# Four more head pairs of a fused attention kernel worked through in two column parts, with a new order of work

## The chip, the cores and the metric

The kernel runs on all 8 cores of one Trainium2 chip. Each core works alone: cores 0 to 3 share the first sequence, cores 4 to 7 the second. The metric is the device time of one execution in microseconds (us), that of the slowest core, median of 3 runs.

The engines go by the short names of the profile: PE is TensorE, PEld its weight load, ACT is ScalarE, DVE is VectorE, POOL is GpSimd, SP is SyncE, whose queue starts most transfers. PSUM has 8 banks, which the matmuls write and the other engines read.

## The reference

The input is x of 2 sequences x 1024 tokens x 128. Cut to what matters:

```python
# first block, on a = layernorm(x)
scores = (a Wq + bq)(a Wk + bk)^T / sqrt(128), causal; top 8 of each row kept; softmax
x = x + (attn (a Wv + bv)) Wo + bo
# second block, on z = layernorm(x)
h = rms(z, n1_w)
q, k = rms(heads(h wq^T), qn_w), rms(heads(h wk^T), kn_w)      # 16 heads of width 8
attn = softmax(causal(q k^T / sqrt(8)));  ao = heads(attn v) wo^T, first 32 columns zero
y = z + ao
xf = rms(y, n2_w)
weights = the top 2 of softmax(xf gate^T), renormed
moe = sum over 4 experts of weight * expert(xf)                # gelu and silu networks, 256 wide
x = x + y + moe (first 32 columns zero)
```

## The kernel before

Each core computes all 1024 rows of the first block for its sequence, in 8 tiles of 128 tokens, and then answers for 256 tokens of its own (every fourth token of the sequence: 32 of each tile). For these it runs the second block's attention against all keys, and the experts. Keys and values of the second block are made in 4 groups g of 2 tiles.

**Items.** The whole program is a list of small items, each named kind.number. A string SCHEDULE (line 167) lists them all; each engine walks the list and issues the items that are its own, so the string sets the order on every engine. For PE items, "@b" gives the PSUM bank. Nothing else decides the order. An engine works strictly in its order and waits on semaphores; before a PE item, `bank_free` waits until whatever last used its bank (and the next one, for an item that takes two) has been read.

The items of which the change and the prediction speak:

- `keyT`, `qT` (PE) turn keys and queries; `takeK`, `takeQ` (ACT) copy them out of PSUM. `kq`, `takekq`, `rms` (DVE), `seed` (ACT), `kn`, `r1`, `hi`, `mid`, `lo`, `more` make the normed keys and queries ahead of them. `rms.12` is DVE's L895, the first to wait for `seed.2` (ACT L764, L766).
- `m` (PE L1245, L1247): the scores of one or several head pairs of a group of queries, 64 rows x up to 1024 keys, in two banks. `mr` (DVE L923) takes each row's maximum. `most` (POOL L656, L658) writes the maxima into the queries, `qT2` (PE L1092) turns them, `takeQ2` (ACT L569) copies them. `m` and `mr` come in 22 units; 0 to 5 serve the queries of the first 128 own tokens, 6 to 9 and 14 to 17 those of group 2 (768 keys), 10 to 13 and 18 to 21 those of group 3 (1024 keys).
- `s2` (PE L1261, on the diagonal L1266), `e2` (ACT L795), `v2` (PE L1276): the second attention, in steps. A step is one half of the own tokens (hf, 0 or 1), four head pairs (quad, 0 or 1), one block of 128 keys (kb) and a range of columns. `s2` makes the scores, 8 matmuls with 128 keys down and the queries across, in two banks; `e2` takes the exponential into one of 4 buffers of `pt`; `v2` multiplies with the values, 4 matmuls of which the trace shows two passes each, into one bank for each quad of each half.
- `sums`, `inverse`, `heads` (DVE L945, L949, L956), `back`, `aoT`, `proj`, `xfT`, `gate` (PE L1085, L1288, L1294) close the attention; `hb` and `down` (PE L1309, L1319), `act` (ACT L814 to L818), `out` (DVE L1076) are the experts. ACT loads the table for gelu (L810) after the last `e2`.

**Steps before.** `steps()` (line 106) makes 30. The first half has 4 for each quad, 256, 192, 128 and 64 columns wide. The second half's quad 0 has 8: five of 256 columns, then 192, 128 and 64. Its quad 1 is done in two parts: columns 0 to 127 with 6 steps, columns 128 to 255 with 8. Part one needs only the queries of group 2, part two those of group 3; a step of full width needs both:

```python
wait_sides(pe, "takeQ2", 4 * hf + 2 * quad + (1 if c0 + wdt > P else 0))
```

A column of a step is half a column of each matmul: a step of 256 columns moves 128 columns through each of its 8 `s2` matmuls and 256 through each `v2` matmul, and its `e2` is of 128 x 1024 elements; a step of 128 has 64, 128 and 128 x 512.

The units `mr.6` to `mr.9` stand before `most.4`, `qT2.4`, `takeQ2.4` (quad 0, group 2), `mr.10` to `mr.13` before number 5 (quad 0, group 3), `mr.14` to `mr.17` before number 6 and `mr.18` to `mr.21` before number 7.

Of the kernel before, what the change touches and what calls it, by code (L numbers as in the profile page):

```python
# [164 lines left out]


SCHEDULE = """
pads.0 pads.1 pads.2 values.0 pads.3 takefold.0 ln.0 ln.1 takeX.0 idle.0@3 agg.0 root.0 root.1 takeq.0 fold.0@2 idle.1@1 idle.2@4 xT.0@2 ln.2 ln.3
fold.1@3 q.0@2 agg.1 takefold.1 takeX.1 takeq.1 exp.0 xT.1@5 exp.1 xn.0 xn.1 xn.2 xn.3 scores.0@2 scores.1@6 root.2 q.1@1 takevo.0 vo.0@3 takeX.2 ln.4
ln.5 ln.6 scores.2@0 ln.7 takeT.0 exp.2 agg.2 takeT.1 top.0 takeq.2 xT.2@4 negm.0 negm.1 negm.2 exp.3 choose.0 scores.3@2 exp.4 turn.0@7 turn.1@6  # L170
takeT.2 top.1 q.2@5 choose.1 takeT.3 av.0@0 av.1@6 exp.5 takevo.1 xn.4 xn.5 xn.6 xn.7 takeT.4 select.0 scores.4@4 turn.2@7 scores.5@0 turn.3@6 top.2
select.1 choose.2 bias.0 takez.0 top.3 negm.3 negm.4 scores.6@2 choose.3 vo.1@6 av.2@4 av.3@7 turn.4@5 rden.0 negm.5 select.2 rden.1 x1.0 bias.1 x1.1
scores.7@0 zT.0@6 takeT.5 stats.0 select.3 top.4 turn.5@4 stats.1 choose.4 kq.0@7 av.4@5 av.5@6 top.5 z.0 select.4 choose.5 top.6 rden.2 zT.1@0
turn.6@1 select.5 zc.0 kq.1@0 choose.6 rden.3 x1.2 x1.3 turn.7@3 exp.6 exp.7 stats.2 stats.3 zroot.0 takekq.0 takez.1 top.7 z.1 av.6@1 takeT.6
choose.7 v.0@2 v.1@3 idle.3@2 zT.2@2 zc.1 av.7@0 kq.2@5 qT.0@6 keyT.0@1 keyT.1@5 seed.0 select.6 select.7 v.2@3 keyT.2@2 keyT.3@4 takekq.1 rms.0 m.0@5
qT.1@2 zT.3@7 rden.4 rden.5 rms.1 x1.4 x1.5 takeT.7 stats.4 stats.5 rms.2 m.1@2 m.2@0 z.2 seed.1 takeV.0 hi.0 kq.3@5 moreh.0 mid.0 takez.2 v.3@7 m.3@3
m.4@6 rms.3 rms.4 qT2.0@5 negm.6 qT2.1@1 keyT.4@2 keyT.5@0 s2.0@4 negm.7 rms.5 rms.6 hi.1 kn.0 rms.7 m.5@2 qT.2@0 takeV.1 zroot.1 s2.1@6 s2.2@0 nqk.0
m.6@4 m.7@2 mid.1 s2.3@6 zroot.2 rms.8 rms.9 v2.0@1 takekq.2 v2.1 v2.2 v2.3 m.8@5 qT.3@4 r1.0 lo.0 more.0 rden.6 r1.1 rden.7 moreh.1 takeK.0 x1.6 x1.7
stats.6 stats.7 keyT.6@0 keyT.7@7 rms.10 m.9@2 more.1 takeQ.0 rms.11 qT2.2@1 qT2.3@4 m.10@6 s2.4@0 m.11@4 s2.5@2 z.3 rms.12 m.12@6 rms.13 rms.14
s2.6@0 s2.7@2 seed.2 zc.2 zc.3 takeK.1 takeK.2 takeV.2 takeK.3 m.13@4 m.14@0 kn.1 mr.0 qT2.4@2 m.15@6 v2.4@2 v2.5 r1.2 m.16@3 takeQ.1 mr.1 mr.2  # L180
qT2.5@1 v2.6 v2.7 rms.15 more.2 s2.8@5 rms.16 m.17@0 back.0@4 mr.3 s2.9@2 m.18@5 m.19@0 s2.10@2 v2.8@7 s2.11@5 hi.2 lo.1 v2.9 takez.3 m.20@2 qT2.6@1
rms.17 rms.18 mid.2 rms.19 mr.4 mr.5 moreh.2 r1.3 moreh.3 s2.12@5 back.1@4 takekq.3 m.21@0 s2.13@2 s2.14@5 v2.10 v2.11 v2.12 takeV.3 seed.3 mr.6
more.3 takeQ2.0 takeQ2.1 s2.15@0 s2.16@5 sums.0 s2.17@3 takeK.4 takeK.5 v2.13 e2.0 takeQ.2 v2.14 v2.15 mr.7 mr.8 mr.9 mr.10 mr.11 mr.12 mr.13 mr.14
mr.15 mr.16 sums.1 mr.17 inverse.0 heads.0 mr.18 mr.19 hi.3 e2.1 e2.2 s2.18@5 s2.19@1 mid.3 e2.3 takeQ.3 y.0 y.1 zroot.3 mr.20 mr.21 inverse.1 heads.1
takeK.6 takeK.7 v2.16@0 v2.17 qT2.7@7 y.2 takeQ2.2 takeQ2.3 e2.4 e2.5 e2.6 e2.7 aoT.0@3 takeQ2.4 takeQ2.5 s2.20@4 s2.21@6 s2.22@1 sums.2 e2.8 e2.9
e2.10 e2.11 v2.18 v2.19 v2.20 takeQ2.6 s2.23@5 e2.12 e2.13 e2.14 proj.0@7 x2.0 x2.1 x2.2 base.0 e2.15 e2.16 e2.17 e2.18 s2.24@1 s2.25@3 sums.3 v2.21
e2.19 v2.22 v2.23 logits.0 logits.1 logits.2 s2.26@5 s2.27@1 takeQ2.7 v2.24 v2.25 takeA.0 e2.20 e2.21 e2.22 e2.23 e2.24 inverse.2 logits.3 logits.4
s2.28@3 inverse.3 xfT.0@7 s2.29@5 v2.26 v2.27 v2.28 v2.29 e2.25 e2.26 e2.27 gate.0@7 e2.28 heads.2 heads.3 weights.0 win.0 back.2@5 hb.0@1 hb.1@4
back.3@0 win.1 win.2 hb.2@6 hb.3@7 hb.4@3 aoT.1@1 e2.29 weights.1 hb.5@0 hb.6@2 proj.1@1 takeF.0 hb.7@6 hb.8@5 act.0 act.1 act.2 gtanh.0 hb.9@7
hb.10@3 hb.11@6 silu.0 silu.1 act.3 kn.2 hb.12@4 x2.3 hb.13@1 hb.14@5 takeA.1 act.4 act.5 act.6 act.7 down.0@3 act.8 weights.2 x2.4 weights.3 base.1  # L190
win.3 xfT.1@6 win.4 weights.4 weights.5 x2.5 glu.0 glu.1 weights.6 weights.7 weights.8 act.9 act.10 act.11 act.12 out.0 out.1 lo.2 down.1@0 down.2@1
logits.5 logits.6 logits.7 act.13 takeF.1 act.14 act.15 act.16 hb.15@4 hb.16@2 gate.1@3 hb.17@6 hb.18@4 hb.19@7 logits.8 logits.9 win.5 win.6 silu.2
out.2 weights.9 weights.10 win.7 win.8 win.9 out.3 hb.20@6 hb.21@5 weights.11 down.3@2 weights.12 weights.13 silu.3 weights.14 weights.15 weights.16
hb.22@6 hb.23@4 most.0 most.1 act.17 kn.3 weights.17 glu.2 glu.3 lower.0 hb.24@0 hb.25@1 act.18 act.19 hb.26@4 lo.3 act.20 most.2 most.3 hb.27@7
gtanh.1 act.21 act.22 act.23 hb.28@6 act.24 act.25 out.4 out.5 most.4 most.5 most.6 most.7 root.3 root.4 root.5 out.6 out.7 hb.29@0 down.4@3 down.5@2
down.6@1 down.7@7 act.26 act.27 act.28 act.29
"""


# [1200 lines left out]
```

## Time and profile before

| what | value |
|---|---|
| median of 3 runs | 99.27 us (99.17 to 100.26) |
| the profiled execution's own time | 99.27 us |
| its span, slowest core (core 2) | 97.4 us |
| spans of all cores | 96.8 to 97.4 us |
| granted TensorE clock, mean by core | 0.996 to 1.000 |
| busy: PE, DVE, ACT, POOL | 91.7, 79.8, 64.9, 30.5 us |

The profile is of one execution, on its slowest core, timed from that core's first instruction to its last. 1.9 us of the own time lie outside the span. The ends of matmuls are modelled, so PE's busy share says less than the starts of its rows: where the next row starts as soon as the columns of the last have gone through, PE did not wait. A row of the timeline merges like neighbours ("x16").

### The profile page before, as it was taken

Reading aid. Unit: us, or ns where it says so; the run is one execution under the profiler, and the core shown is the slowest. Engines: PE = TensorE matmul, PEld = TensorE weight load, DVE = VectorE, ACT = ScalarE, POOL = GpSimd, SP = SyncE. Lnnn points to the kernel's source line nnn. Section 1 sums busy time; section 2 is a strip of 40 time slices with the busy share of each in tenths; the row PEclk is TensorE's granted clock in tenths of the full one; section 3 lists DMA queues with packets and bytes.
Section 4 is the critical chain, followed back from the end, with each engine's and each line's share of the span. In section 5 each row is a group of like instructions: output and inputs, shape, how many; then the busy total and the mean of one; then the engine's idle time right before and its main releaser. Section 6 shows DMA issues by size and latency. Waiting matters only on the chain.

```text
span 97.4 us, 3270 instructions; the slowest of 8 cores (96.8 to 97.4 us)
## 1 busy us (share of the span) xinstructions
PE 91.7 (94%) x1266; PEld 71.2 (73%) x1266; DVE 79.8 (82%) x265; ACT 64.9 (67%) x157; POOL 30.5 (31%) x83
## 2 busy tenths in 40 slices
...
DMA packets 2384, 4.19 MB, mean 43 GB/s; under 512 B 320, under 2 KB 1856, under 8 KB 2368
## 3 DMA queue, kind: packets, MB, share of 16 engines
...
q10 hardware_dynamic: 432, 0.34, 1.2%
...
q14 instruction: 6, 0.05, 0.2%
...
## 4 chain that ended last, share of the span: by engine, by line
PE 46%; DVE 27%; POOL 9%; issue 6%; ACT 5%; DMA 4%; DVEq 0%; POOLq 0%; ACTq 0%
PE ps L1309 9%; PE ps L1276 8%; DVE mx L923 7%; PE ps L1245 6%; PE ps L1261 5%; DVE m L843 5%; PE ps L1319 4%; DMA xs<-in_x 4%; DVE repl L849 3%; DVE psel L857 3%; PE ps L1085 3%; PE ps L1222 2%; PE ps L1247 2%; DVE tmp L498 2%; ACT kst L548 2%
## 5 line engine op out<-in xcount | busy, mean ns | idle before, releaser
L923 DVE TENSOR_REDUCE mx<-ps 128x1 f32<-128x768 f32 (+3 forms) x22 | 23.7, 1118 | 0.4 <-PE ps L1247 0.3
L795 ACT ACTIVATE pt<-ps 128x512 f32<-128x512 f32 (+3 forms) x30 | 19.1, 686 | 3.2 <-PE ps L1266 1.5
L1245 PE MATMUL ps<-kst,qst 64*64 64x512 bf16 (+1 forms) x96 | 13.5, 349 | 0.0
L1276 PE MATMUL ps<-pt,vg 128*32 128x128 f32 (+3 forms) x240 | 10.3, 299 | 0.0
L1176 PE MATMUL ps<-xT,qT 128*128 128x512 f32 (+3 forms) x24 | 9.2, 498 | 0.4 <-ACT qT L724 0.3
L1191 PE MATMUL ps<-vo,pselT 128*128 128x129 f32 x72 | 9.0, 277 | 0.0
L1191 PEld LDWEIGHTS ps<-vo,pselT 128*128 128x128 f32 x72 | 8.5, 191 | 0.8 <-ACT prob L737 0.6
L1261 PEld LDWEIGHTS ps<-qst,kst 64*128 64x128 bf16 x240 | 5.4, 94 | 4.6 <-issue 1.4
L737 ACT ACTIVATE prob<-ps,negm 128x128 f32<-128x128 f32 (+7 forms) x8 | 5.8, 741 | 4.2 <-DVE repl L849 3.8
L1261 PE MATMUL ps<-qst,kst 64*128 64x64 bf16 (+3 forms) x240 | 8.4, 196 | 0.2
L1247 PE MATMUL ps<-cst,identb 64*64 64x256 bf16 x64 | 8.4, 269 | 0.0
L818 ACT ACTIVATE hid<-ps 128x128 f32<-128x128 f32 x22 | 5.7, 277 | 2.3 <-PE ps L1309 2.3
L1276 PEld LDWEIGHTS ps<-pt,vg 128*32 128x32 f32 x240 | 5.9, 109 | 1.9 <-ACT qst L569 0.2
L656 POOL CAST pad<-mx 128x8 bf16<-128x8 f32 x8 | 1.7, 218 | 15.3 <-DVE mx L923 15.3
L1245 PEld LDWEIGHTS ps<-kst,qst 64*64 64x64 bf16 x96 | 4.2, 105 | 3.1 <-issue 0.5
L843 DVE MAX8 m<-ps 128x8 f32<-128x128 f32 (+7 forms) x8 | 6.0, 755 | 0.4 <-PE ps L1178 0.4
L744 ACT COPY pselT<-ps 128x128 f32<-128x128 f32 (+7 forms) x8 | 5.0, 641 | 1.9 <-PE ps L1184 1.8
L849 DVE MATCH_REPLACE8 repl<-m,ps 128x128 f32<-128x128 f32 (+7 forms) x8 | 6.0, 747 | 0.0
L648 POOL TENSOR_SCALAR negm<-m 128x1 f32<-128x1 f32 x8 | 2.9, 359 | 9.9 <-DVE m L843 9.6
L857 DVE SCALAR_TENSOR_TENSOR psel<-repl,prob 128x128 f32<-128x128 f32 (+7 forms) x8 | 5.9, 749 | 0.0
L1176 PEld LDWEIGHTS ps<-xT,qT 128*128 128x128 f32 x24 | 3.9, 190 | 2.7 <-issue 1.9
L1137 PE MATMUL ps<-idle 128*128 128x128 bf16 x48 | 4.6, 275 | 1.1 <-DVE idle L823 1.0
(171 smaller groups left out, 211.1 us busy)
## 6 DMA issues: line engine op xcount, KB each, us to landing
...
```

Source lines behind the costliest of these rows:

```text
L795: nc.scalar.activation(pt[:, n % NPT, :, :, 0:wdt], two("s2", n, 2 * CH).rearrange("p (a n q) -> p a n q", a=2, n=4)[:, :, :, 0:wdt], ACT. ...
L843: v.max(m8[:, n, :], two("scores", n, P * (n + 1))).then_inc(topped, 1)
L849: v.match_replace(out=repl[:, n % 2, 0:wdt], in_to_replace=m8[:, n, :], in_values=two("scores", n, wdt), imm_value=MARK).then_inc(chosen, 1)
L857: v.scalar_tensor_tensor(out=psel[:, n % 2, 0:wdt], in0=repl[:, n % 2, 0:wdt], scalar=MARK, in1=prob[:, n % 2, 0:wdt], op0=ALU.is_equal, o ...
L923: v.tensor_reduce(mx[:, g, p:p + np_], two("m", n, np_ * keys).rearrange("p (n k) -> p n k", n=np_), AX_X, ALU.max, negate=True).then_inc( ...
L1176: last = mm(bank[:, 0:wdt], qT[:, n * P:(n + 1) * P], xT[:, k0:k0 + wdt], start=True, stop=not diag)
L1191: last = mm(bank_of(what, n)[:, 0:D + 1], pselT[:, n % 2, kb * P:(kb + 1) * P], vo[:, kb, :], start=(kb == 0), stop=(kb == n))
L1245: last = mm(both[rr, at:at + wdt], stack(g)[rr, p + i, :], kst[rr, p + i, k0:k0 + wdt], start=True, stop=not diag)
L1247: last = mm(both[rr, at + wdt - 2 * P:at + wdt], identb[rr, rr], mask_q[rr], start=False, stop=True)
L1261: last = mm(banks[:, a, i, 0:half], kst[rr, p, kb * P:(kb + 1) * P], ql, start=(i == 0), stop=not diag, skip_group_check=True)
L1276: last = mm(bank[32 * i:32 * i + 32, :, at:at + half], vg[:, kb, 4 * quad + i, :], pt[:, n % NPT, :, i, 0:half], start=first, stop=final)
L1309: last = mm(bank_of(what, n)[:, 0:P], wt, rr, start=(q == 0), stop=(q == nr - 1))
```

## The change

In `steps()` the second half's quad 0 is now also done in two parts, of 6 and 8 steps, as quad 1 is: 36 steps in place of 30. The steps of quad 0 are 8 to 21, those of quad 1 22 to 35. The string SCHEDULE is another one, with all items of all engines in a new order and new banks (29 lines of it before, 30 now; the diff below shows one of each). No other line differs; all lines below the string stand one further down.

```diff
@@ steps()
-            apart = (hf, quad) == (OT - 1, 1)
+            apart = hf == OT - 1
@@ SCHEDULE
-takeT.2 top.1 q.2@5 choose.1 takeT.3 av.0@0 av.1@6 exp.5 takevo.1 xn.4 xn.5 xn.6 xn.7 takeT.4 select.0 scores.4@4 turn.2@7 scores.5@0 turn.3@6 top.2
...
+mr.16 mr.17 mr.18 e2.5 e2.6 e2.7 e2.8 e2.9 e2.10 e2.11 e2.12 s2.6@4 s2.7@2 y.0 y.1 mr.19 takeQ2.5 inverse.0 m.14@6 kn.2 pads.3 e2.13 e2.14 m.15@4
```

The first place is PE between the units `m.16` and `m.18`, in the middle of the second attention. L1245 and L1247 are `m`, L1261 and L1266 `s2`, L1276 `v2`, L1092 `qT2`, L1085 `back`. Before, from `m.16` on:

```order
L1245 MATMUL ps<-kst,qst 64x512 x2
L1245 MATMUL ps<-kst,qst 64x256 x2
L1247 MATMUL ps<-cst,identb 64x256 x2
L1092 MATMUL ps<-identb,pad 64x64 x8
L1276 MATMUL ps<-pt,vg 32x2x64 x4
L1276 MATMUL ps<-pt,vg 32x2x32 x4
L1261 MATMUL ps<-qst,kst 128x128 x8
L1245 MATMUL ps<-kst,qst 64x512 x2
L1245 MATMUL ps<-kst,qst 64x256 x2
L1247 MATMUL ps<-cst,identb 64x256 x2
L1085 MATMUL ps<-ident,avs 128x128 x2
```

In the changed kernel, from `s2.10` and `s2.11` behind `m.16` to `m.17` (`m` is now L1246 and L1248, `s2` L1262 and L1267, `v2` L1277, `qT2` L1093):

```order
L1262 MATMUL ps<-qst,kst 128x64 x16
L1277 MATMUL ps<-pt,vg 32x2x64 x8
L1262 MATMUL ps<-qst,kst 128x64 x8
L1267 MATMUL ps<-cst 128x4x32 x2
L1262 MATMUL ps<-qst,kst 128x32 x8
L1267 MATMUL ps<-cst 128x4x32 x2
L1093 MATMUL ps<-identb,pad 64x64 x8
L1246 MATMUL ps<-kst,qst 64x512 x2
L1246 MATMUL ps<-kst,qst 64x256 x2
L1248 MATMUL ps<-cst,identb 64x256 x2
```

Between `m.16` and `m.17` one step stood, `s2.8`; now four `s2` and two `v2` stand there, and `qT2.5` has moved from right behind `m.16` to right ahead of `m.17`. In the new string these are m.16@0 s2.10@3 s2.11@5 v2.8@7 v2.9 s2.12@2 s2.13@0 qT2.5@4 m.17@5.

The second place is ACT between `takekq.2` and the third `seed`. L760 and L761 are `takekq`, L548 is `takeK`, L562 `takeQ`, L764 and L766 `seed`. Before:

```order
L760 ACTIVATE sq<-ps 128x384
L761 COPY kq<-ps 128x384
L548 COPY kst<-ps 128x8x64
L562 COPY qst<-ps 128x8x32
L764 ACTIVATE logs<-val 128x48
L766 ACTIVATE inv<-logs 128x48
```

In the changed kernel (each line one further down):

```order
L761 ACTIVATE sq<-ps 128x384
L762 COPY kq<-ps 128x384
L549 COPY kst<-ps 128x8x64 x2
L563 COPY qst<-ps 128x8x32
L765 ACTIVATE logs<-val 128x48
L767 ACTIVATE inv<-logs 128x48
```

A second copy of keys, `takeK.1`, now stands ahead of `seed.2`; before it stood behind it.

## Rows read from the trace of the kernel before

**Rows 1.** The page: busy time by engine.
```profile
PE 91.7 (94%) x1266; PEld 71.2 (73%) x1266; DVE 79.8 (82%) x265; ACT 64.9 (67%) x157; POOL 30.5 (31%) x83
```
**Rows 2.** Busy time by stretch: us, then each engine's busy us (instructions), clock.
```profile
57.00:64.00 7.00, 6.97 (x130) 3.80 (x128) 7.00 (x8) 3.52 (x8) 0.90 (x4) 1.00 0.01 2
64.00:81.00 17.00, 16.94 (x422) 10.94 (x422) 10.17 (x26) 14.49 (x26) 2.35 (x7) 1.00 0.01 4
81.00:95.00 14.00, 14.00 (x132) 13.57 (x124) 11.18 (x71) 9.21 (x35) 0.61 (x1) 1.00 0.03 7
```
**Rows 3.** Timeline of DVE: start us, us, engine, instruction, [idle before].
```profile
36.86 0.43 DVE L522 TENSOR_TENSOR pad<-kq,pad 128x256 bf16<-128x256 f32 x1 [0.58 <-ACT pad L773]
41.62 0.21 DVE L895 TENSOR_TENSOR scr<-inv 128x48 f32<-128x48 f32 x1 [0.50 <-ACT inv L766]
...
64.78 0.41 DVE L945 COPY avs<-ps 128x256 f32<-128x256 f32 x1
65.12 0.95 DVE L923 TENSOR_REDUCE mx<-ps 128x1 f32<-128x768 f32 x1
...
70.94 1.22 DVE L923 TENSOR_REDUCE mx<-ps 128x1 f32<-128x1024 f32 x1 [0.31 <-PE ps L1247]
```
**Rows 4.** Timeline of PE, 56 to 82 us, same columns.
```profile
56.10 0.51 PE L1245 MATMUL ps<-kst,qst 64*64 64x512 bf16 x4
...
64.06 0.40 PE L1261 MATMUL ps<-qst,kst 64*128 64x128 bf16 x8
64.39 0.51 PE L1245 MATMUL ps<-kst,qst 64*64 64x512 bf16 x4
...
67.74 0.40 PE L1261 MATMUL ps<-qst,kst 64*128 64x128 bf16 x8
68.06 0.64 PE L1276 MATMUL ps<-pt,vg 128*32 128x256 f32 x8
68.64 0.62 PE L1245 MATMUL ps<-kst,qst 64*64 64x512 bf16 x4
...
69.20 0.29 PE L1092 MATMUL ps<-identb,pad 64*64 64x64 bf16 x8
...
70.17 0.62 PE L1245 MATMUL ps<-kst,qst 64*64 64x512 bf16 x4
...
70.83 0.34 PE L1261 MATMUL ps<-qst,kst 64*128 64x96 bf16 x8
...
74.07 0.41 PE L1261 MATMUL ps<-qst,kst 64*128 64x64 bf16 x16
74.41 0.64 PE L1276 MATMUL ps<-pt,vg 128*32 128x128 f32 x16
74.98 0.31 PE L1092 MATMUL ps<-identb,pad 64*64 64x64 bf16 x8
...
81.14 0.39 PE L1294 MATMUL ps<-w,xfT 128*128 128x4 f32 x2
```
**Rows 5.** Timeline of ACT, 39 to 81 us, same columns.
```profile
39.58 0.47 ACT L761 COPY kq<-ps 128x384 f32<-128x384 f32 x1
40.17 0.58 ACT L548 COPY kst<-ps 128x512 f32<-128x512 f32 x1
...
64.50 1.02 ACT L795 ACTIVATE pt<-ps 128x1024 f32<-128x1024 f32 x1 [0.69 <-PE ps L1261]
...
75.87 4.86 ACT L795 ACTIVATE pt<-ps 128x512 f32<-128x512 f32 x10
```
**Rows 6.** Groups of ACT by shape, 57 to 81.2 us: count, busy us, mean ns.
```profile
L795 ACT ACTIVATE pt<-ps 128x512 f32<-128x512 f32 x14 | 7.6, 597 | 0.2
L795 ACT ACTIVATE pt<-ps 128x1024 f32<-128x1024 f32 x6 | 6.0, 1023 | 2.3 <-PE ps L1261 1.4 <-PE ps L1266 0.7
```
**Rows 7.** Timeline of POOL: the maxima `most.5` and `most.7`.
```profile
62.34 0.22 POOL L656 CAST pad<-mx 128x8 bf16<-128x8 f32 x1 [4.02 <-DVE mx L923]
...
72.23 0.22 POOL L656 CAST pad<-mx 128x8 bf16<-128x8 f32 x1 [5.57 <-DVE mx L923]
```

More of the change, by code:

```diff
@@ L167 @@
 SCHEDULE = """
-pads.0 pads.1 pads.2 values.0 pads.3 takefold.0 ln.0 ln.1 takeX.0 idle.0@3 agg.0 root.0 root.1 takeq.0 fold.0@2 idle.1@1 idle.2@4 xT.0@2 ln.2 ln.3
-fold.1@3 q.0@2 agg.1 takefold.1 takeX.1 takeq.1 exp.0 xT.1@5 exp.1 xn.0 xn.1 xn.2 xn.3 scores.0@2 scores.1@6 root.2 q.1@1 takevo.0 vo.0@3 takeX.2 ln.4
-ln.5 ln.6 scores.2@0 ln.7 takeT.0 exp.2 agg.2 takeT.1 top.0 takeq.2 xT.2@4 negm.0 negm.1 negm.2 exp.3 choose.0 scores.3@2 exp.4 turn.0@7 turn.1@6
-takeT.2 top.1 q.2@5 choose.1 takeT.3 av.0@0 av.1@6 exp.5 takevo.1 xn.4 xn.5 xn.6 xn.7 takeT.4 select.0 scores.4@4 turn.2@7 scores.5@0 turn.3@6 top.2
@@ L172 @@
[L172 to L195, printed above, removed]
@@ L196 @@
-down.6@1 down.7@7 act.26 act.27 act.28 act.29
+pads.0 pads.1 idle.0@5 idle.1@6 ln.0 ln.1 takefold.0 values.0 takeX.0 takefold.1 agg.0 pads.2 takeq.0 takeX.1 takeq.1 exp.0 exp.1 takevo.0 takeX.2
+takeT.0 takeT.1 exp.2 fold.0@2 ln.2 ln.3 agg.1 idle.2@7 xT.0@1 xn.0 xn.1 takeq.2 xn.2 xn.3 fold.1@2 ln.4 ln.5 ln.6 ln.7 root.0 root.1 exp.3 exp.4
+takeT.2 takeT.3 q.0@6 xT.1@0 scores.0@6 scores.1@2 takevo.1 q.1@0 root.2 vo.0@4 scores.2@1 xT.2@0 scores.3@3 agg.2 negm.0 negm.1 negm.2 top.0
+turn.0@0 turn.1@4 choose.0 q.2@5 av.0@2 av.1@7 bias.0 top.1 choose.1 xn.4 xn.5 xn.6 xn.7 exp.5 exp.6 select.0 top.2 select.1 choose.2 takez.0 takeT.4
@@ new lines @@
+negm.3 negm.4 top.3 scores.4@4 scores.5@0 bias.1 choose.3 takeT.5 takekq.0 rden.0 exp.7 select.2 turn.2@6 rden.1 x1.0 x1.1 takez.1 stats.0 takeT.6
+select.3 scores.6@2 top.4 seed.0 stats.1 choose.4 takekq.1 top.5 negm.5 z.0 zroot.0 negm.6 select.4 turn.3@4 top.6 nqk.0 takeT.7 rden.2 av.2@7 seed.1
+takeV.0 choose.5 choose.6 vo.1@5 av.3@6 scores.7@4 rden.3 zc.0 zT.0@0 negm.7 select.5 x1.2 x1.3 hi.0 turn.4@2 turn.5@0 moreh.0 kq.0@7 stats.2 stats.3
+mid.0 takez.2 hi.1 top.7 z.1 av.4@2 av.5@7 takeV.1 choose.7 zT.1@5 zc.1 mid.1 turn.6@0 kq.1@6 turn.7@3 select.6 select.7 rms.0 v.0@5 takekq.2 rden.4
```

21 lines of the change are left out of this document (added).

## The prediction

> **What bounds the kernel now.** I read the busy times first, then the stretches, then the timelines of the engines side by side. Over the span PE is busy 94%, DVE 82%, ACT 67% [rows 1], but PE's share is modelled, so it says little. The stretches say more [rows 2]: from 57 to 64 us PE and DVE are both full (6.97 and 7.00 us of 7) while ACT has 3.5 us of work; from 64 to 81 us DVE falls to 10.2 of 17 and ACT rises to 14.5; from 81 to 95 us PE is full alone with the experts. So three engines share the second attention, and the question is which of them a shift of work would help.
>
> The starts of PE's rows answer it. Take the step `s2.11` and its `v2.9`, 256 columns wide: `s2` starts at 67.74, `v2` at 68.06, the next item at 68.64 [rows 4], with nothing between. I went through all items of PE from `m.9` at 56.10 to `gate.0` at 81.14 in this manner: 25.04 us, in which like items take like times within 0.1 us. If each is counted at its undisturbed time they sum to about 24.4. Some 0.6 us are left for waits in the whole stretch. PE is thus the bound, or within half a microsecond of it, with DVE close behind: its last unit of maxima starts at 70.94 after a wait of 0.31 [rows 3], and `most.7` follows at 72.23 [rows 7]. Work that is moved earlier gains only what PE still waits for.
>
> **What the split costs on PE.** A wide step is 0.90 us (67.74 to 68.64) [rows 4]. Two narrow steps done as a couple, `s2 s2 v2 v2`, are 0.91 us: 74.07, 74.41, 74.98. So a split is nearly free if the halves run in couples: 5 x 0.01 = 0.05 us for the five wide steps, and about 0.1 us for the step of 192 columns, which becomes one of 128 and one of 64. The diagonal matmuls stay as many as they were. Sum 0.15 us.
>
> What is not free is the change of tile form. `m` of 1024 keys starts at 68.64 and `qT2`, of the same 64*64 form, at 69.20: 0.56 us. `m.21` starts at 70.17 and `s2`, of form 64*128, at 70.83: 0.66 us [rows 4]. The columns are the same, so a change of form costs 0.10 us. The Trainium skill (TensorEngine Tiling (Array Packing), Key Properties) states that a change of tiling mode drains the engine, and here the trace agrees, with 0.10 us. I counted the changes of form in both orders from `m.9` to `gate.0`, taking `m`, `qT2`, `qT` as one form, `s2`, `v2`, and the 128*128 items as the others: 43 before, 50 now. Seven more make 0.7 us. With the 0.15 the undisturbed PE work of the stretch grows by 0.85 us.
>
> Another rule of the same page (Instruction Overhead) speaks against the change more strongly: about 60 cycles for each matmul. The change adds 6 steps of 8 `s2` matmuls and 8 `v2` passes, 96 in all, and 60 cycles at 2.4 GHz are 25 ns, so by it the sum would gain 2.4 us. The trace disagrees: two steps' 16 `s2` matmuls take 0.34 us, 21 ns each with their columns and the change of form in it.
>
> **What it costs on ACT.** One `e2` of 128x1024 is 1023 ns, two of 128x512 are 2 x 597 = 1194 ns [rows 6]. Five times 171 ns, and about the same for the 192 one, is 1.0 us more. The Trainium skill (ScalarE: Activation LUTs, Rules for kernel authors) budgets about 0.3 us for each ACTIVATE besides its elements, which would be 1.8 us; the trace shows less. This is cover, not path: ACT has 2.5 us free between 64 and 81, and 3.5 between 57 and 64 [rows 2]. I take nothing for it. If that cover were gone it would be the whole 1.0.
>
> **What moves earlier, and what is then late.** The first narrow steps need only the maxima of group 2, so `s2.8` no longer waits for `takeQ2.5`. Before it starts at 64.06 [rows 4]. But in the new order it uses bank 0, which `m.13` held, and so waits for `mr.13`, whose end releases `most.5` at 62.34 [rows 7]. It can start at about 62.3, that is 1.7 us earlier, and ACT's `e2.8`, at 64.50 before [rows 5], with it.
>
> The price stands a little further on. `m.17` now uses banks 5 and 6, behind `s2.11`, and stands behind `s2.10`, `s2.11`, `v2.8`, `v2.9`, `s2.12`, `s2.13` and `qT2.5`. `s2.10` uses bank 3, which held the first half's sums: free when DVE's copy `sums.1` is done. DVE does it one unit of maxima (0.86) earlier than before (64.78) [rows 3], so it ends at about 64.3. From there, at undisturbed times: `s2.10`, `s2.11` 0.34, `v2.8`, `v2.9` 0.57, `s2.12`, `s2.13` 0.4, `qT2.5` 0.12, `m.17` 0.5 (64.39 to its successor was 0.55) [rows 4], and 0.2 for two signals: 66.4. `mr.17` started at 65.12 [rows 3]. So DVE, which waited nowhere here, stalls 1.3 us, and all that is behind it on DVE is late: `mr.18` to `mr.21`, then `heads.0`. With `m.18` behind `e2.14` and `m.20` behind `e2.18` by their banks I put the end of `mr.21` at 74.0 to 74.4 instead of 72.1. Who waits for that: `most.7`, then `qT2.7` on PE. Before, `qT2.7` started at 74.98 [rows 4], 2.2 us after the maxima were there, because PE had a backlog. That slack of 2.2 us is what covers the stall. In the new order PE reaches `qT2.7` at about 75.9 by its own work, so the cover just holds. Behind `takeQ2.7` ACT again has ten `e2` of the narrow sort, 4.86 us as before [rows 5]. Net of the stall and the earlier start I come to 0.3 us more waiting on PE than before; the bounds are -0.6 (all waits of the stretch gone) and +1.3 (the stall uncovered).
>
> **Upstream.** ACT now does `takeK.1` ahead of `seed.2`. `takekq.2` starts its second half at 39.58, a copy like `takeK.1` takes 0.58 us (that at 40.17) [rows 5], and DVE already waits 0.50 us for that seed at 41.62 [rows 3]. Part is made good, since two row sums that waited 0.58 us at 36.86 [rows 3] for ACT are now covered by other DVE work; what the order puts behind it waits for `takekq.2` all the same. I take 0.25 us, bounds 0 and 0.8.
>
> **Behind 81 us** both orders issue the same experts' items nearly in the same sequence, 14 us of full PE [rows 2]. I take 0.
>
> **Sum.** 0.85 + 0.3 + 0.25 = 1.4 us. The profiled execution's own time, 99.27 us, is also the median of the runs shown; so 100.7 us. A difference under 1% (1.0 us) can hardly be told from none in this kernel.
>
> **The rivals.**
>
> A. The halves fill the gaps. If PE is not the bound between 57 and 81, its rows being close only because they were queued, then the earlier start counts. For it: ACT waits on PE for 2.3 us ahead of its wide exponentials [rows 6], DVE's last unit waits 0.31, and `s2.8` could start 1.7 us earlier. Against it: 0.6 us of waits in 25 us of PE. Its place is `qT2.7`: if that starts before 74.98, by as much as the gate is earlier. The point from which it decides is when more than 0.85 us of PE waits go. Price -1.0 us (the 1.7 less the added PE work of 0.7 to 0.85): 98.3 us.
>
> B. The split is neutral. Drains fall together with waits that are there anyway, the stall is covered, `seed.2` is not late: +0.2 us, 99.5 us. For it: couples cost 0.91 against 0.90, 0.6 us of waits are there to absorb. Against it: seven more changes of form on a full engine.
>
> C. The stall on DVE is not covered. `mr.21` ends 2.2 us late or more, upstream adds its 0.8, and `qT2.7` waits for `most.7`. Price: 0.85 + 1.3 + 0.8 = 3.0 us, 102.2 us. For it: PE and DVE are both full from 57 to 64 [rows 2], so each waits for the other once one is late. Against it: 2.2 us of slack at the end of the chain.
>
> **How the numbers follow.** The forecast 0.48, C 0.18, B 0.22, A 0.12. The forecast's own range is 99.9 to 101.5 (bounds of the waits, halved). The whole range leaves out a tenth at each end: 98.6 (past most of A) to 102.1 (most of C). Faster by over 1% (under 98.3) is most of A, 0.10. Within 1% is B, the rest of A and the low edge of the forecast, 0.30. Slower is the rest, 0.60.
>
> **What would show it.** In the changed profile: `gate.0` at 82.2 to 82.8 instead of 81.14; the same 14 us behind it; DVE idle ahead of L924 for over 1 us in sum between 63 and 72, against 0.31; the last unit of maxima ending near 74; couples of narrow steps at 0.91 us. L896's wait for ACT near 42 us grows to 0.7 or more. The prediction is wrong if `gate.0` starts by 81.2, or if PE's starts between 57 and 81 sum to no more than before in spite of seven more changes of form; then the queue of PE was hiding waits.

## The result, and the profile after

The changed kernel takes 100.41 us (median of 4 runs, 100.27 to 100.42), the kernel before 99.33 us beside it (4 runs, 99.17 to 100.26). The ratio is 1.0107, with a 95% interval of 1.0067 to 1.0147: 1.1 us slower. The forecast was 100.7 us. Core 0 is the slowest, with a span of 98.5 us at a granted clock of 1.000, so the difference lies inside the span.

The page first: the busy times by engine, which answer to [rows 1], and of the costliest groups those of DVE's maxima and ACT's exponentials.

```profile
PE 93.1 (95%) x1362; PEld 73.2 (74%) x1362; DVE 79.7 (81%) x265; ACT 65.9 (67%) x163; POOL 30.5 (31%) x83
...
L924 DVE TENSOR_REDUCE mx<-ps 128x1 f32<-128x768 f32 (+3 forms) x22 | 23.9, 1120 | 3.1 <-PE ps L1248 2.9
L796 ACT ACTIVATE pt<-ps 128x512 f32<-128x512 f32 (+3 forms) x36 | 19.9, 598 | 6.7 <-PE ps L1262 3.3
```

PE has 96 matmuls more (6 steps of 16) and ACT 6 exponentials more. DVE does the same work as before but now stands idle for 3.1 us ahead of its maxima, where it was 0.4 us. The largest new idle time on the page is thus on DVE, and the rest of this document is on why it is not the cause.

The timeline of PE shows the stretch (the answer to [rows 4]).

```profile
56.27 0.51 PE L1246 MATMUL ps<-kst,qst 64*64 64x512 bf16 x4
...
58.66 0.29 PE L1093 MATMUL ps<-identb,pad 64*64 64x64 bf16 x8
59.10 0.62 PE L1246 MATMUL ps<-kst,qst 64*64 64x512 bf16 x4 [0.15 <-DVE mx L924]
...
62.92 0.29 PE L1262 MATMUL ps<-qst,kst 64*128 64x64 bf16 x8
...
66.30 0.49 PE L1246 MATMUL ps<-kst,qst 64*64 64x512 bf16 x4
66.63 0.27 PE L1248 MATMUL ps<-cst,identb 64*64 64x256 bf16 x2
66.83 0.43 PE L1277 MATMUL ps<-pt,vg 128*32 128x128 f32 x8
67.19 0.41 PE L1262 MATMUL ps<-qst,kst 64*128 64x64 bf16 x16
67.53 0.65 PE L1277 MATMUL ps<-pt,vg 128*32 128x128 f32 x16
68.17 0.62 PE L1246 MATMUL ps<-kst,qst 64*64 64x512 bf16 x4
...
76.39 0.31 PE L1093 MATMUL ps<-identb,pad 64*64 64x64 bf16 x8
...
82.63 0.39 PE L1295 MATMUL ps<-w,xfT 128*128 128x4 f32 x2
```

`m.9` starts at 56.27 (56.10 before), `s2.8` at 62.92 (64.06), `m.17` at 66.30 (64.39), `qT2.7` at 76.39 (74.98), `gate.0` at 82.63 (81.14). From `m.9` to `gate.0` that is 26.36 us where it was 25.04. Almost nowhere does PE wait: the row at 59.10, `m.12`, is the worst.

And the timeline of DVE (the answer to [rows 3]):

```profile
41.88 0.21 DVE L896 TENSOR_TENSOR scr<-inv 128x48 f32<-128x48 f32 x1 [0.65 <-ACT inv L767]
...
64.82 0.96 DVE L924 TENSOR_REDUCE mx<-ps 128x1 f32<-128x768 f32 x1 [0.32 <-PE ps L1248]
66.94 0.96 DVE L924 TENSOR_REDUCE mx<-ps 128x1 f32<-128x768 f32 x1 [1.16 <-PE ps L1248]
68.94 1.23 DVE L924 TENSOR_REDUCE mx<-ps 128x1 f32<-128x1024 f32 x1 [1.04 <-PE ps L1248]
...
72.35 2.35 DVE L924 TENSOR_REDUCE mx<-ps 128x1 f32<-128x1024 f32 x2
```

The stall forecast ahead of `mr.17` is there, 1.16 us, and a second one of 1.04 us ahead of `mr.18`. The last maxima end at 74.70.

Since PE hardly waits, the starts of its items cut a run into pieces that can be compared. Behind `m.0` they repeat from core to core within 0.02 us, but for one or two pieces of e5, e7, e8 and e11, which spread over 0.05 to 0.2 us; the piece ahead of `m.0` spreads over 0.1 to 1.0 us. All runs of this case in that cut, medians over the eight cores of the profiled execution, in us (worked out from the starts of the first matmul of `xT.0`, `m.0`, `m.9`, `gate.0` and `down.7`):

| kernel | time, median | xT.0 to m.0 | m.0 to m.9 | m.9 to gate.0 | gate.0 to down.7 | sum |
|---|---|---|---|---|---|---|
| before | 99.2 to 99.3 | 35.50 | 14.05 | 25.03 | 13.31 | 87.89 |
| changed | 100.41 | 35.51 | 14.21 | 26.36 | 12.97 | 89.05 |
| e1_forms | 99.91 | 35.51 | 14.05 | 25.75 | 13.29 | 88.60 |
| e2_twice | 100.02 | 35.51 | 14.05 | 26.12 | 13.09 | 88.77 |
| e3_old_ahead | 101.11 | 35.49 | 14.05 | 26.36 | 12.97 | 88.87 |
| e4_seed | 99.63 | 35.50 | 14.43 | 25.03 | 13.29 | 88.25 |
| e5_m17_twice | 100.36 | 35.50 | 14.21 | 26.36 | 12.97 | 89.04 |
| e6_m19_twice | 101.43 | 35.52 | 14.21 | 27.41 | 12.97 | 90.11 |
| e7_new_order_30 | 101.36 | 36.66 | 14.71 | 24.85 | 13.41 | 89.63 |
| e8_new_order_36 | 103.18 | 37.08 | 14.46 | 26.17 | 13.09 | 90.80 |
| e9_behind_30 | 98.75 | 35.52 | 14.05 | 25.79 | 12.08 | 87.44 |
| e10_behind_36 | 100.99 | 35.50 | 14.05 | 24.41 | 14.96 | 88.92 |
| e11_new_ahead_30 | 99.66 | 35.51 | 14.33 | 25.24 | 13.29 | 88.37 |
| e12_old_ahead_again | 100.87 | 35.48 | 14.05 | 26.36 | 12.98 | 88.87 |

The change adds 0.16 us ahead of `m.9`, 1.33 us from there to `gate.0`, and gives back 0.34 us in the experts: 1.16 us on PE, 1.08 us between the medians. Counting each item of the stretch at the undisturbed time of its like (as in the prediction), the PE work itself goes from 24.22 to 25.06 us, 0.84 us more, and the waits from 0.81 to 1.30 us. Only the 1.33 us are read directly; how they divide depends on which row counts as undisturbed. With the shortest time that an item takes in any run between the same forms ahead and behind, the work is 24.55 and 25.46 us, 0.91 more, and the waits are 0.48 and 0.90. The last two pieces are read together where experts' items stand ahead of `gate.0`, as in e9 and e10.

### The profile page after: what moved, and what is told of

It reads as the page before. It is cut to its first block, busy times and chain, and to the rows that moved or that the text cites. A ratio compares the mean times of both kernels' runs of the same rounds, so it can differ in the third digit from the quotient of the medians.

```text
span 98.5 us, 3479 instructions; the slowest of 8 cores (97.7 to 98.5 us)
## 1 busy us (share of the span) xinstructions
PE 93.1 (95%) x1362; PEld 73.2 (74%) x1362; DVE 79.7 (81%) x265; ACT 65.9 (67%) x163; POOL 30.5 (31%) x83
## 4 chain that ended last, share of the span: by engine, by line
PE 54%; DVE 18%; POOL 9%; issue 6%; ACT 6%; DMA 3%; DVEq 0%; ACTq 0%; POOLq 0%
PE ps L1277 10%; PE ps L1310 9%; PE ps L1246 8%; PE ps L1262 6%; DVE m L844 4%; DVE psel L858 4%; PE ps L1223 4%; PE ps L1320 4%; DMA xs<-in_x 3%; PE ps L1086 3%; PE ps L1248 3%; DVE repl L850 3%; ACT pt L796 3%; PE ps L1093 2%; DVE mx L924 2%
## 5 line engine op out<-in xcount | busy, mean ns | idle before, releaser
L796 ACT ACTIVATE pt<-ps 128x512 f32<-128x512 f32 (+3 forms) x36 | 19.9, 598 | 6.7 <-PE ps L1262 3.3
L1246 PE MATMUL ps<-kst,qst 64*64 64x512 bf16 (+1 forms) x96 | 13.5, 348 | 0.5 <-DVE mx L924 0.5
L1277 PE MATMUL ps<-pt,vg 128*32 128x128 f32 (+3 forms) x288 | 11.2, 278 | 0.1
L1262 PEld LDWEIGHTS ps<-qst,kst 64*128 64x128 bf16 x288 | 6.0, 94 | 4.7 <-issue 1.3
L1262 PE MATMUL ps<-qst,kst 64*128 64x64 bf16 (+3 forms) x288 | 9.0, 191 | 0.0
L1248 PE MATMUL ps<-cst,identb 64*64 64x256 bf16 x64 | 8.4, 269 | 0.0
L1277 PEld LDWEIGHTS ps<-pt,vg 128*32 128x32 f32 x288 | 6.9, 109 | 1.9 <-issue 0.6
L1246 PEld LDWEIGHTS ps<-kst,qst 64*64 64x64 bf16 x96 | 4.1, 105 | 3.3 <-DVE mx L924 0.8
L1138 PE MATMUL ps<-idle 128*128 128x128 bf16 x48 | 5.1, 291 | 1.0 <-DVE idle L824 1.0
```

The lines of the kernel that those rows point to most:

```text
L796: nc.scalar.activation(pt[:, n % NPT, :, :, 0:wdt], two("s2", n, 2 * CH).rearrange("p (a n q) -> p a n q", a=2, n=4)[:, :, :, 0:wdt], ACT. ...
L1246: last = mm(both[rr, at:at + wdt], stack(g)[rr, p + i, :], kst[rr, p + i, k0:k0 + wdt], start=True, stop=not diag)
L1248: last = mm(both[rr, at + wdt - 2 * P:at + wdt], identb[rr, rr], mask_q[rr], start=False, stop=True)
L1262: last = mm(banks[:, a, i, 0:half], kst[rr, p, kb * P:(kb + 1) * P], ql, start=(i == 0), stop=not diag, skip_group_check=True)
L1277: last = mm(bank[32 * i:32 * i + 32, :, at:at + half], vg[:, kb, 4 * quad + i, :], pt[:, n % NPT, :, i, 0:half], start=first, stop=final)
```

## The experiments

The theory after these profiles: PE is the bound; more work in seven changes of tile form is most of the loss, the order upstream a little, and DVE's stalls are slack. The rival: DVE, last in the chain of maxima, makes PE late.

**One: changes of form alone.** The kernel before with some of its `v2` and `s2` items exchanged behind `m.21`, so that 49 changes of form stand in the stretch in place of 43. No item is added. PE's items from there to `qT2.7`:

```
-v2.10 v2.11 v2.12 s2.15@0 s2.16@5 s2.17@3 v2.13 v2.14 v2.15 s2.18@5 s2.19@1 v2.16@0 v2.17
+v2.10 v2.11 s2.15@0 v2.12 s2.16@5 v2.14 v2.13 s2.17@3 v2.15 s2.18@5 v2.16@0 s2.19@1 v2.17
```

> The kernel before with the same 30 steps, banks and instructions; on PE alone s2.15, v2.13 and v2.14, and s2.19 change places with their neighbours, so that couples of steps are broken up and the tile form changes 49 times in the stretch m.9 to gate.0 instead of 43. Theory (PE is full there and each change costs 0.10 us): gate.0 at 81.7 instead of 81.14, time 99.9 us. Rival (the drains fall into waits that are there anyway, as in the second attention's last third ACT sets the pace): gate.0 within 0.1 us of 81.14, time 99.3 us.

Measured: 99.91 us (6 runs), ratio 1.0086 [1.0057, 1.0116]; `m.9` to `gate.0` 25.75 us, 0.72 us more. The timeline of PE in this run:

```profile
72.63 0.64 PE L1276 MATMUL ps<-pt,vg 128*32 128x256 f32 x8
73.20 0.29 PE L1261 MATMUL ps<-qst,kst 64*128 64x64 bf16 x8
73.42 0.75 PE L1276 MATMUL ps<-pt,vg 128*32 128x128 f32 x16
74.10 0.29 PE L1261 MATMUL ps<-qst,kst 64*128 64x64 bf16 x8
74.32 0.32 PE L1276 MATMUL ps<-pt,vg 128*32 128x64 f32 x8
74.58 0.29 PE L1261 MATMUL ps<-qst,kst 64*128 64x64 bf16 x8
74.80 0.43 PE L1276 MATMUL ps<-pt,vg 128*32 128x128 f32 x8
```

No row has a wait in brackets, and from `qT2.7` on every item of PE starts 0.67 to 0.72 us later than before. Six changes between the forms of `s2` and `v2`, 0.72 us: 0.12 us each where PE is full. The forecast of this run's time is met, and its rival, drains that fall into waits, is not. The Trainium skill (TensorEngine Tiling (Array Packing), Key Properties) says that a change of tiling mode drains the engine, and this is its price here.

**Two: one unit of maxima twice, before.** DVE takes the maxima of `m.18` a second time, into a tile that nothing reads.

```diff
+                    if n in (18,):
+                        v.tensor_reduce(spare[:, p:p + np_], two("m", n, np_ * keys).rearrange("p (n k) -> p n k", n=np_), AX_X, ALU.max, negate=True)
```

> The kernel before, with the maximum of unit 18 taken twice (1.13 us more on DVE, the extra result goes to a tile that nothing reads). Theory of the prediction (2.2 us of slack between the last maxima and qT2.7 cover a late DVE): the last maxima end at 73.2, gate.0 stays at 81.14 within 0.1, time 99.3 us. Rival (the late maxima also free banks late: s2.13 stands in the banks of m.20, s2.15 in those of m.21): s2.13 and s2.15 wait, gate.0 0.8 to 1.1 us later, time 100.1 to 100.4 us.

Measured: 100.02 us, ratio 1.0083 [1.0068, 1.0097]; the stretch 26.12 us, 1.09 us more. The timeline of PE:

```profile
66.88 0.40 PE L1264 MATMUL ps<-qst,kst 64*128 64x128 bf16 x8
67.21 0.64 PE L1279 MATMUL ps<-pt,vg 128*32 128x256 f32 x8
68.86 0.40 PE L1264 MATMUL ps<-qst,kst 64*128 64x128 bf16 x8 [1.01 <-DVE mx L926]
```

The row at 68.86 is `s2.11`. It writes bank 5, which `m.18` held, and `mr.18` is a unit late. The rival of this run named `s2.13` and `s2.15` as the items that would wait; the mechanism was the rival's, the place was an earlier one. So the time is lost long ahead of `qT2.7`, at the first step that wants the bank, and the 2.2 us that `qT2.7` had in hand behind the last maxima cover none of it. The prediction's reason for its small stall term has fallen here.

**Three and twelve: the order upstream, from the other side.** The changed kernel behind `m.9` (36 steps), ahead of it order and banks of the kernel before.

> The changed kernel, but with the order and banks of the kernel before ahead of m.9 (on the other engines ahead of the same place); from there on its own. Theory (the two parts add up): m.9 at 56.10 instead of 56.27, the stretch m.9 to gate.0 again 26.36 us, gate.0 at 82.46, time 100.2 us. Rival (the stretch lives on what its own lead-in hands over): m.9 at 56.10 but gate.0 at 82.6 or later, time 100.4 or more.

Measured: 101.11 us (6 runs), higher than the changed kernel, though the trace says 88.87 us to `down.7` against 89.05 us, and no core's span is over 98.5 us. The cut is plain: 14.05 us ahead of `m.9`, as in the kernel before, and 26.36 us behind it, as in the changed one. The upstream order costs the changed kernel 0.16 us, and nothing of it reaches into the stretch. But four of the six executions lie at 101.05 to 101.22 us, the other two at 100.22 and 100.35 us. So the same kernel was run again:

> The changed kernel's 36 steps behind m.9 and the order of before ahead of it, the same file as run e3_old_ahead. There four executions of six took 101.05 to 101.22 us and two 100.22 and 100.35, with core spans of 97.5 to 98.5 us in all. If the higher time belongs to that kernel (theory) it comes back in most executions here; if it was that launch (rival) all executions are at 100.2 to 100.35 us, ratio 1.010. The trace should be that of e3 in either case: m.9 to gate.0 26.36 us.

Measured: 100.87 us (4 runs: 100.88, 100.19, 101.20, 100.87). It belongs to this kernel. The time of an execution less the span of its slowest core is 2.0 to 2.9 us in the first six and 2.6, 1.8, 2.8 and 2.5 us here; with the other kernels it is 1.7 to 2.0 us, but for one execution of e10 at 2.3. What passes outside the spans, the trace can't show. That stays open; for the question at hand the trace of the two runs serves, and their times don't.

**Four: the late seed alone.** The kernel before with `takeK.1` ahead of `seed.2` on ACT, as in the changed kernel. ACT's items:

```
-takeK.0 takeQ.0 seed.2 takeK.1 takeK.2
+takeK.0 takeQ.0 takeK.1 seed.2 takeK.2
```

> The kernel before with one item moved: on ACT the copy takeK.1 stands ahead of seed.2 instead of behind it, as in the changed kernel. Theory of the prediction (this is what upstream costs): DVE's wait for the seed at 41.6 us grows from 0.50 by about a copy, to 0.9 or 1.0, m.9 and gate.0 come 0.25 to 0.45 us later, time 99.5 to 99.8 us. Rival (PE has work enough ahead, and zT.3 is not waited for): the wait grows but m.9 stays at 56.1 within 0.1, time 99.3 us.

Measured: 99.63 us, ratio 1.0037 [1.0022, 1.0052]; from `m.0` to `m.9` 14.43 us, 0.38 us more; the stretch unchanged. DVE's timeline:

```profile
42.18 0.21 DVE L895 TENSOR_TENSOR scr<-inv 128x48 f32<-128x48 f32 x1 [0.91 <-ACT inv L766]
```

The wait was 0.50 us before [rows 3], and is 0.65 us in the changed kernel. The price of the exchange is real, and in the changed kernel, where this piece is 0.16 us longer, the order around it makes more than half of that good.

**Five and six: is DVE's stall slack?** The changed kernel with one unit of maxima taken twice as in the second experiment: once `m.17`, between the two stalls; once `m.19`, behind them.

> The changed kernel with one more DVE instruction: the maxima of m.17 (768 columns, 0.96 us) are taken a second time, into a tile that nothing reads. Its place is just behind DVE's first stall of 1.16 us and just ahead of its second of 1.04 us. Theory: the stalls that the new order puts on DVE (1.16 + 1.04 us) are true slack, since PE is the bound and DVE only waits for input; work of 0.96 us put there is absorbed: gate.0 at the same distance from m.9 as in the changed kernel (26.36 us), time 100.4 us (ratio to the kernel before 1.011). Rival (DVE and PE wait for each other through the banks, so each us of DVE late costs PE one): stretch 27.3 us, time 101.3 us (1.021).

> The same edit at m.19 (1024 columns, 1.2 us), behind the stalls, where DVE has no idle time until the last maxima end. Theory: a unit of maxima that is late behind the stalls holds its two banks, and the steps and maxima that want them are late on PE by nearly the whole of it: m.9 to gate.0 about 27.4 us instead of 26.36, time 101.3 to 101.5 us (ratio 1.021 to 1.023). Rival, the one of the prediction (PE comes to qT2.7 well after the maxima, so lateness at the end of DVE's chain is covered): stretch 26.4 us, 100.4 us (1.011).

Measured: 100.36 us for `m.17`, ratio 1.0107 [1.0094, 1.0120], the stretch 26.36 us; and 101.43 us for `m.19`, ratio 1.0219 [1.0206, 1.0232], the stretch 27.41 us. DVE's timeline in the first:

```profile
67.03 0.96 DVE L926 TENSOR_REDUCE spare<-ps 128x1 f32<-128x768 f32 x1 [1.16 <-PE ps L1251]
67.90 0.95 DVE L927 TENSOR_REDUCE mx<-ps 128x1 f32<-128x768 f32 x1
69.02 1.22 DVE L927 TENSOR_REDUCE mx<-ps 128x1 f32<-128x1024 f32 x1 [0.18 <-PE ps L1251]
```

The extra 0.87 us come out of the second stall, which shrinks from 1.04 to 0.18 us, and nothing else moves. PE's timeline in the second:

```profile
71.57 0.62 PE L1249 MATMUL ps<-kst,qst 64*64 64x512 bf16 x4
72.03 0.27 PE L1251 MATMUL ps<-cst,identb 64*64 64x256 bf16 x2
73.13 0.62 PE L1249 MATMUL ps<-kst,qst 64*64 64x512 bf16 x4 [0.83 <-DVE mx L927]
```

This is `m.21`, which writes the banks that `m.19` held. So both are true of one kernel. After `m.17`, DVE had read the bank by 67.90 us in the changed kernel, and the next item that wants it, `s2.17`, started at 68.96: lateness of 0.87 us is free. After `m.19` the bank was read by about 71.95 us and `m.21` wanted it at 72.14: here nearly all of the lateness, 1.05 us, comes through.

**Seven and eight: new orders from the start.** For the 30 steps and for the 36 an order and banks for all engines, worked out with the durations of the traces.
PE's items from `zT.0` to `zT.2`, before and with the new 30:

```
-zT.0@6 turn.5@4 kq.0@7 av.4@5 av.5@6 zT.1@0 turn.6@1 kq.1@0 turn.7@3 av.6@1 v.0@2 v.1@3 idle.3@2 zT.2@2
+zT.0@3 turn.4@4 scores.7@1 v.0@3 idle.3@5 turn.5@5 kq.0@7 av.4@4 av.5@0 zT.1@1 turn.6@2 kq.1@5 turn.7@6 av.6@3 av.7@1 zT.2@0
```

> The kernel before with its 30 steps kept, and a new order and new banks on all engines, worked out with 0.12 us less PE work for each change of tile form that is saved (41 from m.9 to gate.0 instead of 43) and with the waits of the trace. Theory (an order alone can take out the waits that are left, the split can not): m.9 to gate.0 about 24.3 us instead of 25.03, and something ahead of m.9; time about 98.2 us, ratio 0.99. Rival (the order of before leaves nothing, its 0.6 us of waits being tied to others): 99.2 us, ratio 1.00 or above.

> The changed kernel's 36 steps, with order and banks worked out in the same manner as in the run with 30 steps (47 changes of form against 41 there, 50 in the changed kernel). Theory (the split itself costs some 0.9 to 1.0 us, in six changes of form, six more steps' waits and copies, in whatever order it is put): 0.9 to 1.0 us slower than the run with 30 steps, 99.1 to 99.3 us, ratio 1.000 to 1.002 to the kernel before and 1.1 us faster than the changed kernel. Rival (the cost was in the order that the change came with; in a good order the halves are free): the same time as the run with 30 steps within 0.2 us.

Measured: 101.36 us, ratio 1.0203 [1.0190, 1.0216], and 103.18 us, ratio 1.0404 [1.0369, 1.0440]. The first theory failed. The table says where: 1.2 and 1.6 us are lost ahead of `m.0`, another 0.7 and 0.4 us up to `m.9`. Behind it the 30 steps took 24.85 us (24.3 expected), the 36 took 26.17 us. From `m.9` to `down.7` the pair stands 1.00 us apart (38.26 and 39.26 us), as kernel before and changed kernel do (38.34 and 39.33 us). The times themselves differ by 1.8 us. The medians in the table account for 1.2 of it; the rest is the slowest core, since in the second run the cores spread over 36.9 to 38.0 us ahead of `m.0`, and the slowest has a span of 101.6 us where the median core has 100.6.

**Nine and ten: new orders behind `m.9` only.** All engines are left as in the kernel before up to there. The first and the last part of PE's items that differ, in the run with 30 steps:

```
-m.14@0 qT2.4@2 m.15@6 v2.4@2 v2.5 m.16@3 qT2.5@1 v2.6 v2.7 s2.8@5
+m.14@4 v2.4@0 v2.5 v2.6 v2.7 qT2.4@1 m.15@6 qT2.5@2 m.16@4 back.0@0 s2.8@1
...
-s2.29@5 v2.26 v2.27 v2.28 v2.29 gate.0@7 back.2@5 hb.0@1 hb.1@4 back.3@0 hb.2@6
+s2.29@1 xfT.0@7 v2.26 v2.27 v2.28 v2.29 back.2@7 hb.0@4 hb.1@2 back.3@0 gate.0@1 hb.2@3
```

> The kernel before, left as it is on every engine up to m.9, with a new order and banks behind it, for the same 30 steps. It is worked out with the durations and the signal delays refitted to all traces so far (the stretch from m.9 to gate.0 of five kernels within 0.15 us), and experts' items may stand among the last steps. Theory (the runs with orders new from the start lost it ahead of m.9; behind m.9 an order can still be bettered by some tenths): m.0 to m.9 14.05 us as before, m.9 to the last down.7 37.4 us instead of 38.34, time 98.3 us, ratio 0.991. Rival (what such a working-out promises is lost on the chip again, since the order of before leaves nothing): 99.2 us or more, ratio 1.000 or more.

> The same for the changed kernel's 36 steps: all engines up to m.9 as in the kernel before, order and banks new behind it. Theory (the split costs PE its changes of form and its added work in any order, and a good order can only take out waits): m.9 to down.7 38.3 us, that is 0.9 us more than the 30 steps of the other run, time 99.2 us, ratio 1.000, and 0.9 us slower than the run with 30 steps. Rival (the order the change came with is its whole cost): within 0.2 us of the run with 30 steps. Second rival (a good order is tied to the wide steps): over 1.3 us behind the run with 30 steps.

Measured: the 30 steps 98.75 us (12 runs), ratio 0.9951 [0.9926, 0.9976]: faster than both kernels, by half of what was expected. The 36 steps 100.99 us (6 runs), ratio 1.0168 [1.0122, 1.0215]; its executions spread from 100.29 to 101.55 us, and the profiled one is the fastest of them. In four of the other five the slowest core has a span of 99.2 to 99.8 us at a granted clock of 0.989 to 0.997, where most cores have about 98 us, so the pair is compared by the trace. On PE from `m.9` to `down.7`: 37.87 and 39.37 us, 1.50 us apart. The 36 steps missed their forecast (38.3 us on PE, 99.2 us) by far, and the gap to the 30 is the one that their second rival named: over 1.3 us, a good order being tied to the wide steps. The page of the run with 36 steps has this line on the maxima:

```profile
L924 DVE TENSOR_REDUCE mx<-ps 128x1 f32<-128x768 f32 (+3 forms) x22 | 24.0, 1118 | 1.1 <-PE ps L1248 1.0
```

Here two thirds of DVE's idle time ahead of the maxima are gone, 1.1 us instead of 3.1, and from `m.9` to `down.7` PE takes 39.37 us instead of 39.33. To take out the stalls gained nothing in this order. With undisturbed times, counted as for the table, the PE work of this piece is 37.0 us before, 37.9 changed, 36.9 in e9 and 37.9 in e10. The order of e9 gained 0.1 us of work and 0.4 us of waits. The split costs 0.8 to 0.9 us of work between the two kernels of the case and 1.0 us here, and here the 36 steps were left with 0.5 us more waits than the 30, for which no run shows the reason. Both orders were worked out in one manner; that neither could be bettered is not shown.

**Eleven: the new order upstream, alone.** Up to `m.9` as the changed kernel, 30 steps as before behind it.

> The kernel before with the changed kernel's order and banks up to m.9 alone (first attention, norms, keys, queries of the first half), 30 steps behind it as before. Theory (upstream costs what the traces show between the first transpose and m.9, 0.17 us, and nothing behind): m.0 to m.9 14.2 us instead of 14.05, m.9 to gate.0 25.05, time 99.4 us, ratio 1.002. Rival (the upstream order is made for what follows and disturbs the 30 steps): m.9 to gate.0 25.5 us or more, time over 99.8 us.

Measured: 99.66 us, ratio 1.0046 [1.0021, 1.0071], 0.28 us more from `m.0` to `m.9` and 0.21 us more behind. PE's timeline:

```profile
52.71 0.51 PE L1245 MATMUL ps<-kst,qst 64*64 64x512 bf16 x4 [0.38 <-DVE mx L923]
```

This is `m.7`, which waits for a bank, by as much as it does in the changed kernel. What comes on top is `m.9`, in the bank of `m.7`. With the old steps DVE does `sums.0` ahead of `mr.7`, and `sums.0` waits for the `v2` items, which the new order upstream puts behind `m.8`:

```profile
55.60 0.42 DVE L945 COPY avs<-ps 128x256 f32<-128x256 f32 x1 [0.39 <-PE ps L1276]
```

So `mr.7` is late, and `m.9` starts 1.11 us behind the keys turned ahead of it, where it is 1.00 in the changed kernel. Neither theory hit: upstream costs 0.49 us on PE with the old steps behind it, three times what it costs in the changed kernel. The two orders were made to go together.

## Why the prediction held, and which of its steps did not

- **PE is the bound from 57 to 81 us: right.** In e1 six changes of form on PE alone came through whole, and in e5 0.87 us of work on DVE did not. Items of the stretch sum to its length but for 0.5 to 0.8 us of waits before (the prediction had 0.6) and 0.9 to 1.3 us after. DVE is close behind, as the prediction said: its lateness in e2 and e6 came through almost whole.
- **The split costs 0.85 us of PE work: right,** 0.84 to 0.91 us. The price of a change of form was put at 0.10 us and came out at 0.12 us in the run made for it; seven of them are 0.84 us, which with the 0.15 us put down for the halves would be 0.99. No run has 36 steps with as few changes as the 30, so how much of the loss is changes and how much the halves themselves is worked out and not shown. Against it stood about 60 cycles for each matmul (the Trainium skill, TensorEngine Tiling (Array Packing), Instruction Overhead), by which the sum, as an estimate, would have had 2.4 us; the 96 added matmuls and the changes of form together made 0.84 to 0.91 us. The prediction took these cycles as an extra for each matmul. The same section puts them as a floor ("A matmul with free_dim=1 has same latency as free_dim=60"), and for a floor the trace of before does speak:

```profile
70.83 0.34 PE L1261 MATMUL ps<-qst,kst 64*128 64x96 bf16 x8
71.01 0.22 PE L1266 MATMUL ps<-cst 64*128 64x128 bf16 x2
71.07 0.28 PE L1261 MATMUL ps<-qst,kst 64*128 64x64 bf16 x8
71.18 0.22 PE L1266 MATMUL ps<-cst 64*128 64x128 bf16 x2
72.77 0.26 PE L1261 MATMUL ps<-qst,kst 64*128 64x32 bf16 x8
72.88 0.21 PE L1266 MATMUL ps<-cst 64*128 64x128 bf16 x2
```

From start to start, eight matmuls of 96 columns take 0.18 us, eight of 64 columns 0.11 and eight of 32 columns 0.11. So the time no longer falls below 64 columns, and the halves of the five wide steps have 64, which fits a couple that costs no more than a wide step.

- **`s2.8` starts 1.7 us earlier:** 1.1 us (62.92). It lost 0.17 us upstream and 0.32 us at `m.12`.
- **`m.17` at 66.4 and a stall of 1.3 us on DVE: the stall right, 1.16 us, by luck in part.** The 66.4 us were the end of `m.17`, at which `mr.17` could start. `m.17` itself started at 66.30, and `mr.17` at 66.94. The start that was counted from was late: `s2.10` began at 64.71, behind `m.16` (64.16), where the prediction let it go with `sums.1` at 64.3. That `mr.17` was 1.8 us later than before (65.12) and still waited only 1.16 us is because DVE came to it later too, having waited 0.32 us for `m.16`. A second stall of 1.04 us ahead of `mr.18` was not named, and the last maxima ended at 74.7, not at 74.0 to 74.4.
- **"That slack of 2.2 us is what covers the stall": wrong as a reason.** The stall cost nothing, but not thanks to `qT2.7`. In e2 and e6 DVE was late while that slack was there, and PE lost 1.1 us at `s2.11` and at `m.21`, well ahead of `qT2.7`. What covers the stall is that no item of PE wants the banks of `m.17` before `s2.17` at 68.96: e5 put 0.87 us of work on DVE there and lost nothing.
- **Net waits +0.3 us: the size somewhat low (+0.42 to +0.49), the place wrong.** The largest single part is 0.32 us at `m.12` (59.10), a place that the prediction did not look at. In the changed order `qT2.4` stands ahead of it where `s2.5` stood, so PE comes earlier to banks that `mr.10` has not yet freed. `m.12` starts 2.83 us behind `m.9`; before it was 2.84, with `s2.5` done in the time that is now waited:

```profile
58.94 0.62 PE L1245 MATMUL ps<-kst,qst 64*64 64x512 bf16 x4
```

The stall on DVE has little part in the sum: from `s2.8` on the waits of over 0.05 us come to 0.22 us.

- **Upstream +0.25 us:** +0.16 us from `m.0` to `m.9`, with 14.05 us in e3 as the proof; ahead of `m.0` the medians are the same, 35.50 and 35.51 us. The mechanism named, the late seed, was right (e4, +0.38 us by itself). L896 waited 0.65 us, not the 0.7 or more given as a sign. The instruction at 36.86 whose wait of 0.58 us was to be made good is L522, a subtraction that makes the low parts of the keys, and not a row sum as the prediction has it; its wait is gone in the changed kernel all the same.
- **Behind 81 us nothing: wrong,** -0.34 us. The kernel before waits about 0.5 us among its experts, at `aoT.1`, `hb.18`, `down.6` and `down.7` above all; the changed one waits about 0.1 us. In e2, with the experts' order of before, 0.22 us of it were made good too. The last four `down` items before, and in e2:

```profile
92.92 2.14 PE L1319 MATMUL ps<-w,hid 128*128 128x96 f32 x16
94.04 1.92 PE L1322 MATMUL ps<-w,hid 128*128 128x96 f32 x16
```

Which wait this was on another engine's side was not tried.

So the sum of 1.4 us was high by 0.3 us. The experts' term alone was off by 0.34; the waits, 0.1 to 0.2 too low, and upstream, 0.09 too high, made up for each other in part. That the time came out within 0.3 us rests on the two large readings, the bound and the added work, and on some luck among the small ones. Of the rivals, A (halves fill gaps) fell: `qT2.7` was later, not earlier. B and C fell too: the drains were not hidden, the stall was. That the order rather than the split makes the loss is a rival that the prediction did not have. It fell as well: three pairs with like orders are 0.99, 1.00 and 1.50 us apart from `m.9` to `down.7`, always to the disadvantage of the halves. It fell for the orders tried, that is: the last gap is half a microsecond wider than the first two, and that the order has a part in that half is not ruled out.
